# Gated graph network: r gate accumulated in PSUM, and a new order of TensorE's work in a slot

**Trace summary.** The page is one execution under the profiler, slowest core; times in us unless marked ns, Lnnn a source line. Parts: engine busy times, 40 slices in busy tenths (PEclk is TensorE's granted clock), DMA queues, the critical chain, the costliest instruction groups (busy, mean ns, idle before and its releaser), DMA issues.

```text
span 1025.5 us, 12602 instructions
## 1 busy us (share of the span) xinstructions
PE 1007.8 (98%) x4581; PEld 818.8 (80%) x4581; DVE 715.0 (70%) x1212; ACT 486.9 (47%) x812; POOL 24.9 (2%) x42
## 2 busy tenths in 40 slices
PE   5999999999999999999999999999999999999997
PEld 4888888888888888888888888888888888888886
DVE  5676776677766687756876578756787577766666
ACT  3554454454455444544455444544454445444443
POOL 2000000000000000000000000000000000000000
PEclk9999999999999999999999999999999999999999
DMA  6000003000020001200012000120001100020001
GB/s 225 21 1 1 1 6 118 0 0 0 33 90 0 0 0 41 82 0 0 0 41 82 0 0 0 41 82 0 0 0 61 61 0 0 0 83 1 1 1 41
DMA packets 8738, 28.51 MB, mean 28 GB/s; under 512 B 906, under 2 KB 1428, under 8 KB 8596
## 3 DMA queue, kind: packets, MB, share of 16 engines
q1 hardware_dynamic: 8016, 26.22, 6.8%
q10 hardware_dynamic: 708, 2.10, 0.5%
HBM read 11.54 MB, written 8.39 MB: 19 GB/s over the span
## 4 chain that ended last, share of the span: by engine, by line
PE 97%; issue 1%; DVE 1%; ACT 0%; POOL 0%; DMA 0%; DVEq 0%
PE bank L274 92%; PE bank L287 4%; PE bank L295 1%; PE bank L335 0%; DVE h_first L573 0%; DVE h_first L577 0%; DVE x_out L613 0%; ACT adjT_hi L462 0%; DVE cand L620 0%; ACT hn_hi L462 0%; POOL rstd L251 0%; DMA x_in<-in_x 0%; DVE h_last L623 0%; ACT cand L537 0%; DVEq L41 0%
## 5 line engine op out<-in xcount | busy, mean ns | idle before, releaser
L557 DVE TENSOR_TENSOR a_lo<-bank,a_hi 128x512 fp32r<-128x512 f32 x96 | 65.4, 688 | 151.3 <-ACT a_hi L462 150.5
L274 PE MATMUL bank<-adjT_hi,hn_hi 128*128 128x512 f32 x384 | 153.9, 401 | 0.7 <-ACT adjT_hi L462 0.7
L274 PE MATMUL bank<-adjT_hi,hn_lo 128*128 128x512 f32 x384 | 153.0, 398 | 0.0
L274 PE MATMUL bank<-adjT_lo,hn_hi 128*128 128x512 f32 x384 | 153.0, 398 | 0.0
L462 ACT ACTIVATE a_hi<-bank 128x512 fp32r<-128x512 f32 x96 | 56.5, 596 | 145.8 <-PE bank L274 145.8
L620 DVE TENSOR_TENSOR cand<-z_buf,cand 128x512 f32<-128x512 f32 x96 | 66.5, 693 | 67.2 <-ACT cand L537 67.2
L520 ACT ACTIVATE r_buf<-r_buf,gate_bias 128x512 f32<-128x512 f32 x96 | 68.5, 719 | 82.3 <-DVE r_buf L650 82.3
L537 ACT ACTIVATE cand<-bank,gate_bias 128x512 f32<-128x512 f32 x96 | 66.2, 689 | 73.2 <-PE bank L274 73.2
L462 ACT ACTIVATE rh_hi<-rh 128x512 fp32r<-128x512 f32 x96 | 59.3, 633 | 69.8 <-DVE rh L662 69.8
L274 PEld LDWEIGHTS bank<-adjT_hi,hn_hi 128*128 128x128 f32 x384 | 72.7, 189 | 18.3 <-issue 1.1
L274 PEld LDWEIGHTS bank<-adjT_hi,hn_lo 128*128 128x128 f32 x384 | 72.9, 190 | 17.8
(11 more groups left out here) (83 smaller groups left out, 1956.8 us busy)
## 6 DMA issues: line engine op xcount, KB each, us to landing
x_in<-in_x SPq DMA_DIRECT2D x16, 512.0 KB, 3.5
x_out<-x_in SPq DMA_DIRECT2D x16, 512.0 KB, 3.0
out<-x_out SPq DMA_DIRECT2D x14, 512.0 KB, 2.6
adj_rows<-in_adj ACTq DMA_DIRECT2D x1, 1024.0 KB, 6.5
w_rows<-in_L_gnn_w_w ACTq DMA_DIRECT2D x2, 512.0 KB, 9.7
out<-x_out SPq DMA_DIRECT2D x4, 256.0 KB, 2.2
u_rows<-in_L_gnn_u_w SPq DMA_DIRECT2D x2, 256.0 KB, 9.9
w_rows<-in_L_gnn_w_w SPq DMA_DIRECT2D x1, 512.0 KB, 10.6
```

Of the source, the lines that this page charges most:

```text
L274: last = pe.matmul(dst[:, :], w, m, start=start and i == 0, stop=stop and i == len(passes) - 1)
L557: return dve.tensor_tensor(dst, src, f32(hi), ALU.subtract)
```

**Old kernel.**

| quantity | before |
|---|---|
| time, median of 3 runs | 1026.6 us (1025.92 to 1027.33) |
| span of the profiled execution | 1025.5 us |
| PE busy | 1007.8 us (98%), 4581 matmuls and transposes |
| PE weight loads busy | 818.8 us (80%) |
| DVE busy | 715.0 us (70%), 1212 instructions |
| ACT busy | 486.9 us (47%), 812 instructions |
| granted PE clock, whole span | 1.00 |
| chain that ended last, share of PE | 97% |

**Reference program.**

```python
h = jnp.maximum(_layernorm(x, axis=-1), 0.0)
for _ in range(3):
    a = jnp.einsum('nm,bmd->bnd', adj, h)
    av = jnp.concatenate([a, a], axis=-1)
    z = sigmoid(_lin(av, w3_w, w3_b) + _lin(h, u3_w, u3_b))
    r = sigmoid(_lin(av, w4_w, w4_b) + _lin(h, u3_w, u3_b))
    hv = tanh(_lin(av, w5_w, w5_b) + _lin(r * h, u5_w, u5_b))
    h = (1.0 - z) * h + z * hv
out = x + h
```

**Change tried.** PE accumulates w4*a onto u3*h in the same PSUM bank (`start=False`), so that r's sigmoid on ACT reads the bank directly and DVE's addition for r (L650) is gone. `u_kept` is still copied, for z. PE's list in a slot becomes: end of the previous unit's candidate, aggregation, u3*h, w4, transposes, w3, w5, for every j. The transposes of h to node layout are now done one slot later than before relative to the unit they serve (`turn_hidden(p, j - 1)` in slot j). The transposes of the finished graphs (`turn_last`) take that place in slots 5 and 0, and both go to `turned`. The transposes of a new graph's first h (`turn_first`) come at the end of slots 5 and 0, and what ACT and DVE make of them (`take_first`) comes in slots 0 and 1, between the previous unit's new h and the aggregation's results. ACT's and DVE's lists are put in a matching order, and the first h has semaphores of its own.

```diff
--- before.py
+++ after.py
...
@@ -100,8 +86,9 @@
         u_done, agg_done, r_done, z_done, cand_done = (sem(n) for n in ("u_done", "agg_done", "r_done", "z_done", "cand_done"))
         hn_hi_ready, hn_lo_ready = sem("hn_hi_ready"), sem("hn_lo_ready")
         hf_hi_ready, hf_lo_ready = sem("hf_hi_ready"), sem("hf_lo_ready")
+        hf0_hi_ready, hf0_lo_ready = sem("hf0_hi_ready"), sem("hf0_lo_ready")
         u_copied, a_hi_ready, a_lo_ready = sem("u_copied"), sem("a_hi_ready"), sem("a_lo_ready")
-        r_summed, z_summed, r_ready, z_ready = (sem(n) for n in ("r_summed", "z_summed", "r_ready", "z_ready"))
+        z_summed, r_ready, z_ready = (sem(n) for n in ("z_summed", "r_ready", "z_ready"))
         rh_ready, rh_hi_ready, rh_lo_ready = sem("rh_ready"), sem("rh_hi_ready"), sem("rh_lo_ready")
         keep_ready, cand_ready, zc_ready, h_ready = (sem(n) for n in ("keep_ready", "cand_ready", "zc_ready", "h_ready"))
         out_summed = sem("out_summed")
@@ -267,11 +254,12 @@
 
         @block.tensor
         def _(pe):
-            def products(dst, terms, start=True, stop=True):
+            def products(dst, terms, start=True, stop=True, onto=False):
 
                 passes = [ab for wh, wl, mh, ml in terms for ab in ((wh, mh), (wh, ml), (wl, mh))]
                 for i, (w, m) in enumerate(passes):
-                    last = pe.matmul(dst[:, :], w, m, start=start and i == 0, stop=stop and i == len(passes) - 1)
+                    last = pe.matmul(dst[:, :], w, m, start=start and i == 0, stop=stop and i == len(passes) - 1,
+                                     skip_group_check=onto)
                 return last
 
             def linear(name, dst, c, src_hi, src_lo, blocks=range(C), **flags):
@@ -296,20 +284,15 @@
                                             h_first[s][:, m, c * P:(c + 1) * P], ident[:, :])
                     last.then_inc(first_turned, 1)
 
-            def turn_last(p, s, dst):
+            def turn_last(p, s):
                 pe.wait_ge(h_ready, unit(p, UNITS - SETS + s))
                 for t in range(2):
-                    to_nodes(h_last[s], dst[t], t).then_inc(last_turned, 1)
-
-            def turn_next(p, j):
-
-                s = j % SETS
-                if j < SETS:
-                    turn_first(p, s)
-                else:
-                    pe.wait_ge(h_ready, unit(p, j - SETS))
-                    for t in range(2):
-                        to_nodes(hf[s], turned[t], t).then_inc(h_turned, 1)
+                    to_nodes(h_last[s], turned[t], t).then_inc(last_turned, 1)
+
+            def turn_hidden(p, j):
+                pe.wait_ge(h_ready, unit(p, j))
+                for t in range(2):
+                    to_nodes(hf[j % SETS], turned[t], t).then_inc(h_turned, 1)
 
             def prepare(i):
                 name, m = PREP[i]
@@ -336,14 +319,11 @@
                                                 w_rows[name][:, o_c, i_c * P:(i_c + 1) * P], ident[:, :])
                 last.then_inc(prep_turned, 1)
 
-            def u_part(p, j, first):
-                s = j % SETS
-                pe.wait_ge(hf_hi_ready, unit(p, j))
-                pe.wait_ge(hf_lo_ready, unit(p, j))
-                if not first:
-                    pe.wait_ge(r_summed, unit(*before(p, j)))
-                for c in range(C):
-                    linear("u3", u_r[c], c, hf_hi[s], hf_lo[s]).then_inc(u_done, 1)
+            def candidate_end(p, j):
+                pe.wait_ge(rh_hi_ready, unit(p, j))
+                pe.wait_ge(rh_lo_ready, unit(p, j))
+                for c in range(C):
+                    linear("u5", cand_ps[c], c, rh_hi, rh_lo, start=False).then_inc(cand_done, 1)
 
             def aggregate(p, j, first):
                 s = j % SETS
@@ -370,60 +350,54 @@
                         for i in range(M, EARLY):
                             prepare(i)
 
-            def candidate_end(p, j):
-                for c in range(C):
-                    pe.wait_ge(rh_hi_ready, unit(p, j))
-                    pe.wait_ge(rh_lo_ready, unit(p, j))
-                    linear("u5", cand_ps[c], c, rh_hi, rh_lo, start=False).then_inc(cand_done, 1)
+            def hidden_part(p, j, first):
+                s = j % SETS
+                if j < SETS:
+                    pe.wait_ge(hf0_hi_ready, graph(p, s))
+                    pe.wait_ge(hf0_lo_ready, graph(p, s))
+                else:
+                    pe.wait_ge(hf_hi_ready, later(p, j))
+                    pe.wait_ge(hf_lo_ready, later(p, j))
+                if first:
+                    pe.wait_ge(prep_hi, M + 1)
+                    pe.wait_ge(prep_lo, M + 1)
+                else:
+                    pe.wait_ge(r_ready, unit(*before(p, j)))
+                for c in range(C):
+                    linear("u3", u_r[c], c, hf_hi[s], hf_lo[s]).then_inc(u_done, 1)
 
             def slot(p, j, first, last):
-                if j < SETS:
-                    aggregate(p, j, first)
-                    if first:
-                        pe.wait_ge(prep_hi, M + 1)
-                        pe.wait_ge(prep_lo, M + 1)
-                    if j == 0 and not first:
-                        pe.wait_ge(hf_lo_ready, unit(p, j))
-                        turn_last(p - 1, 0, turned)
-                    if j == 1:
-
-                        pe.wait_ge(keep_ready, unit(p, 0))
-                    u_part(p, j, first)
-                else:
-                    u_part(p, j, first)
-                    aggregate(p, j, first)
                 if not first:
                     candidate_end(*before(p, j))
-                else:
-                    for i in range(EARLY, len(PREP) - 1):
+                aggregate(p, j, first)
+                if first:
+                    for i in range(EARLY, EARLY + 2):
                         prepare(i)
-
                     pe.wait_ge(bias_loaded, 16 * len(BIASES))
+                    pe.wait_ge(hf0_lo_ready, graph(0, 0))
                     pe.transpose(turned[0][:, 0:5 * C], bias_rows[:, :],
                                  ident[0:5 * C, 0:5 * C]).then_inc(bias_turned, 1)
-                pe.wait_ge(u_copied, unit(p, j))
+                hidden_part(p, j, first)
+                pe.wait_ge(a_hi_ready, unit(p, j))
+                pe.wait_ge(a_lo_ready, unit(p, j))
                 if first:
                     pe.wait_ge(prep_hi, EARLY)
                     pe.wait_ge(prep_lo, EARLY)
-                for i in range(C):
-
-                    pe.wait_ge(a_hi_ready, unit(p, j, i))
-                    pe.wait_ge(a_lo_ready, unit(p, j, i))
-                    for c in range(C):
-                        done = linear("w4", u_r[c], c, a_hi, a_lo, blocks=[i], start=i == 0, stop=i == C - 1)
-                        if i == C - 1:
-                            done.then_inc(r_done, 1)
+                for c in range(C):
+                    pe.wait_ge(u_copied, unit(p, j, c))
+                    linear("w4", u_r[c], c, a_hi, a_lo, start=False, onto=True).then_inc(r_done, 1)
                 if first:
                     prepare(len(PREP) - 1)
-                    pe.wait_ge(bias_copied, 1)
                     pe.wait_ge(prep_hi, EARLY + 1)
                     pe.wait_ge(prep_lo, EARLY + 1)
+                elif j == 0:
+                    turn_last(p - 1, 1)
+                elif j == UNITS - 1:
+                    turn_last(p, 0)
+                else:
+                    turn_hidden(p, j - 1)
                 for c in range(C):
                     linear("w3", agg_z[c], c, a_hi, a_lo).then_inc(z_done, 1)
-                if j == 0 and not first:
-                    pe.wait_ge(out_summed, graph(p - 1, 0))
-                if not (last and j == UNITS - 1):
-                    turn_next(*after(p, j))
                 if first:
                     pe.wait_ge(prep_hi, len(PREP))
                     pe.wait_ge(prep_lo, len(PREP))
@@ -431,20 +405,24 @@
                     pe.wait_ge(cand_ready, unit(*before(p, j)))
                 for c in range(C):
                     linear("w5", cand_ps[c], c, a_hi, a_lo, stop=False)
-                if j == 0 and not first:
-                    pe.wait_ge(r_summed, unit(p, j))
-                    turn_last(p - 1, 1, u_r)
+                if j == 0:
+                    if first:
+                        pe.wait_ge(bias_copied, 1)
+                    else:
+                        pe.wait_ge(out_summed, graph(p - 1, 1))
+                    turn_first(p, 1)
+                elif j == UNITS - 1 and not last:
+                    pe.wait_ge(out_summed, graph(p, 0))
+                    turn_first(p + 1, 0)
 
             pe.wait_ge(ident_ready, 1)
             for m in range(M):
                 prepare(m)
             turn_first(0, 0)
             pairs(pe, slot)
-            pe.wait_ge(hn_lo_ready, later(PAIRS - 1, UNITS - 1))
-            turn_last(PAIRS - 1, 0, turned)
             candidate_end(PAIRS - 1, UNITS - 1)
```

(188 more changed lines are left out.)

**After the run.** About level: a run takes 0.17% more time than it did.

| quantity | before | after |
|---|---|---|
| time, median of 20 runs | 1026.92 us (1025.43 to 1027.45) | 1028.75 us (1027.04 to 1029.17) |
| ratio after / before, 95% interval | | 1.0017 (1.0011 to 1.0024) |
| span of the profiled execution | 1025.5 us | 1026.3 us |
| PE busy / weight loads busy | 98% / 80% | 98% / 80% |
| DVE busy | 715.0 us | 647.9 us |

The kernel became slower by 1.8 us, less than 0.2%. DVE lost 67 us of work, and that bought nothing. The runs of one kernel spread over about 2 us, as much as the effect, so the places where time is lost are read from the traces.

A forecast was written before the change was run, and what follows sets the result against it. TensorE was taken to bound the kernel, waiting only at the start and the end. From 1026.6 us, +2.0 for the wait in slot 1 and -0.4 at the end gave 1028.2 us, range 1026.0 to 1031.2.

The forecast's parts named there:

- The wait in slot 1: Slot 1 of each pair: u3*h wants the last low part at 8.4 us, gets it about 8.65; +2.0 us over 8 pairs.
- The removed additions: DVE's 96 additions of 0.69 us (66 us) are removed; none is on the path, so they give nothing by themselves.
- The end: Kernel's end: last graph but one leaves TensorE's and DVE's tail, x_out's addition no longer queues behind it; about -0.4 us.
- The start: Start of the kernel: TensorE's waits there stay as before, no change in time.
- The way to slower that was named: Slot 1: ACT's four copies run unpacked at 0.6 us each, wait 0.7 us per pair, 1032 us; slower by over 0.2%: 0.39.

**Why the prediction was right.**

**The main cause.** The forecast was 1028.2 us, 1.6 us more than the 1026.6 us of the first three runs before; measured were 1028.75 us against 1026.92. The change made the kernel 1.8 us slower (ratio 1.0017, 1.0011 to 1.0024), by one wait. In the second slot of every pair of graphs the first u3*h matmul waits for the low part of the new graph's h. ACT and DVE make it behind the high and low parts of the other graph's new h, though those are only needed a slot later. The wait costs TensorE 0.24 us in each of the 8 pairs, and 1.95 us came together from the first slot to the last. With the copies and subtractions put ahead of those parts, and nothing else changed, the time fell to 1025.96 us beside 1026.49 us for the kernel before, ratio 0.9998 (0.9989 to 1.0007). Compared with that kernel by the start of the first w4 matmul of each slot, the kernel after loses 2.00 us. With one more copy of 128x512 in that place the loss per pair grew from 0.24 to 0.73 us and the ratio to 1.0053 (1.0038 to 1.0069).

**The wait in slot 1, +2.0 us forecast, 1.95 measured.** The prediction laid the slot out from its first matmul by durations of the kernel before: new h at 5.1 us, ACT's last copy done at 7.8, DVE's subtraction at 8.5, TensorE at 8.65, where 8.4 was wanted. Measured from the slot's first matmul in the kernel after: 5.22, 7.83, 8.55 and 8.65 us. The wait, its place and its cause were right. That its size came out to 0.01 us is partly luck, since two things left out cancel. The slot begins behind transposes, where the second matmul starts 0.32 us after the first and not 0.234, so without the wait TensorE would have been there at 8.49 and not at 8.4, and the pure wait is 0.16 us. Behind the wait the first matmul again took 0.31 instead of 0.234 us to its successor, which adds 0.08.

**The removed additions, 0 forecast, 0 measured within the interval.** With DVE adding for r again in the new order (96 additions, 65.5 us) the ratio was 1.0017 (1.0008 to 1.0026), the same. TensorE sets the pace, and with the additions put back DVE waited 122.5 us for w4 in just that place. All the removal gives is 0.47 us more margin before the transposes that overwrite the bank of x's additions.

**The end, -0.4 us forecast, 0.4 in the traces.** The last graph but one no longer has its transposes and additions in the tail: from the last u5 matmul to the end of the span it was 7.73 us before and 7.35 after. The two other profiles of the new order whose last transposes start 0.11 us apart agree with 7.35. In the profile with one more copy they start 0.21 us apart, the granted clock having fallen at 1026.4 us, and it is 7.78 us: the clock at the end can take back the whole term in one execution. No run isolates this term. It agrees with the run that had the slot's wait taken away, whose median lies 0.5 us below the kernel before, but that is within its interval.

**The start.** The forecast was no change. In the profiles the kernel after is 0.74 us ahead when its first w4 matmul starts, because TensorE's starts changed from 0.43 us apart (half clock, 1.2 GHz) to 0.23 us apart (2.4 GHz) at about 20.9 us. In the profile of the kernel before it had the half clock until 22.8 us (transposes 0.21 us apart, then 0.11). The kernel with one more copy has the same list up to there, changed at about 22.9 us and was 0.16 us behind at its first w4 matmul. So the slots' new order costs 0.15 us or so at the start, and the rest is one execution against another. The Trainium skill, in TensorE: Matmul & The Clock Gate, Part 1: The HAM clock gate, says that the number of matmuls at the low clock varies between runs of one kernel; these executions agree: TensorE's list is the same in all five kernels up to there, and three profiles had the full clock by 21.0 us, two only from 22.8 us on. With the clock alike the terms are 0.15 at the start, 1.95 in the slots and -0.38 at the end, 1.7 us in all, and the medians differ by 1.83.

**The way to slower that was named**, ACT's copies 0.6 us apart and 0.7 us of wait per pair, did not come: they started 0.47 to 0.48 apart, as in the trace before. By the same working three spacings of 0.6 instead of 0.48 give 0.36 us more, a wait of 0.6 and not 0.7. That a loss of 0.7 us per pair costs about what was said, 1032 us, the run with one more copy shows: 0.73 us per pair, 1032.17 us.

**What to carry to other kernels.**

When one engine is saturated, work taken off another engine is worth nothing until some wait of the saturated one shortens; what a new order does to the deadline of each operand decides, and here it could be laid out to about 0.1 us from the durations of the trace before. A margin or a wait of that size is then not settled by the layout. In a list that an engine walks in order, put first what is wanted first: here four copies and two subtractions per pair, behind work that was wanted later, were the loss in the slots, on engines busy 48% and 63%. Look for gaps of a pipelined engine in the distance between starts and in the waits of the weight loads. Its busy share and its list of waits hide a gap that is shorter than the overlap of two records, here 0.39 - 0.234 = 0.16 us.

**What the runs showed of the hardware.**

- A wait of 0.16 us of TensorE cost 0.24 us: the start after the first matmul behind the wait comes 0.31 us later instead of 0.234. It is the same behind the longer wait of the run with one more copy (550.65 to 550.96), and behind the transposes of both kernels it is 0.31 to 0.32 us (538.76 to 539.08).
- TensorE started 0.10 us after the end of the DVE subtraction it waited for (547.31 to 547.41; with one more copy, 550.55 to 550.65).
- At the end of the span the clock differed between executions too: the last eight transposes, behind a wait of 2.3 us, start 0.11 us apart in four profiles, where the granted clock fell only after them, and 0.21 us apart in the one with one more copy, where it fell in their midst, at 1026.4 us.
- The granted clock of the records isn't always what TensorE ran at in the first 22 us. In the stretch 19 to 20 us the kernel after is recorded at 0.50, the kernel before at 1.00, and in both the matmuls start 0.43 us apart. The spacing decides. Columns: stretch, its length, busy us and count of PE, PEld, DVE, ACT, POOL, then the clock, DMA share and GB/s; the first row is of the kernel after.

```profile
19.00:20.00 1.00, 1.00 (x4) 0.81 (x3) 0.87 (x2) 0.50 (x2) 0.00 (x0) 0.50 0.00 0
```

The second is of the kernel before:

```profile
19.00:20.00 1.00, 1.00 (x4) 0.81 (x3) 0.87 (x2) 0.43 (x1) 0.00 (x0) 1.00 0.00 0
```
